# Seventh chunk of a code search: one image's norm, its kernels and its diagonals run back to back, and its taps are spread from the middle of the second step

## The chip, the core and the metric

The kernel runs on one core of a Trainium2 chip. The metric is the device time of one execution in microseconds. Five engines work side by side: PE (TensorE, matmuls), DVE (VectorE), ACT (ScalarE), POOL (GpSimd) and SP (SyncE, which issues DMAs here). Each takes its own instructions in order and waits on semaphores that the others raise.

## The reference, cut to what matters

```python
x = x + _L0_conv_ref(_gn(x), ...)
x = x + _L1_conv_ref(_gn(x), L1_conv_codebook)
x = x + _L2_conv_ref(_gn(x), L2_conv_Wk, L2_conv_bk)
x = x + _L3_conv_ref(_gn(x), ...)

def _L1_conv_ref(z, codebook):
    d = jnp.sum(z_flat ** 2, axis=1, keepdims=True) + jnp.sum(codebook ** 2, axis=1) - 2.0 * jnp.matmul(z_flat, codebook.T)
    idx = jnp.argmin(d, axis=1)
    z_q = codebook[idx].reshape(B, H, W, C)
    ...
def _L2_conv_ref(x, Wk, bk):
    pooled = x.mean(axis=(2, 3))
    kern = jax.nn.relu(pooled @ Wk.T + bk)
    kern = kern.reshape(b * c, 1, K, K)
    ...
```

`x` holds two images of 128 channels and 48 by 48 pixels. The part that matters here is the second line, a nearest-code search over 8192 codes, and the third, which normalizes an image in groups of channels, makes a 3 by 3 kernel for each image and channel out of the image's means, and applies it channel by channel (nine taps). The fourth, deformable convolutions, follows.

## The kernel before, in words

The last part of the program, `finale`, runs the search over 4608 pixels in nine chunks of 512 (`n` = 0 to 8). A chunk has four steps (`s`) of 16 units (`k`). In a unit PE makes 128 codes' scores for 512 pixels with three matmuls (lines 1484 to 1486, in one of five PSUM buffers), and DVE folds them into a running maximum (line 1955); the first two units of a step are ACT's (line 1659). PE may only overwrite a buffer once its reader is done, so it runs some units ahead of DVE and no further. After each step PE turns the maxima (`turn`, line 1374, at units 9 and 11 of the next step) and ACT keeps them (line 1595).

Within chunk `n` the previous chunk's pixels get their codes. For each of four groups of pixels DVE finds the best block of codes (`find` and `place_block`, lines 1769 and 1774), POOL gathers that block's codes and multiplies them (lines 2086 and 2098), ACT sums the products (line 1586), DVE picks the code (`fine_find` and `fine_place`, lines 1780 and 1784), and POOL names and fetches it (lines 2106 and 2111). When all four are in, PE turns them (`turn_zq`, line 1394), DVE subtracts (line 1799) and POOL adds the result to `x`.

After six chunks image 0 is whole. The seventh chunk (`n` = `L0` = 6) therefore carries the third part of the reference for image 0 between its units, in `lead` of each engine:

- DVE takes image 0's moments (lines 139 to 143), PE averages them over the channel groups (line 149), DVE forms the variance (`dve_group`, lines 161 to 163), ACT takes its root (line 153), DVE forms scale, shift and the pooled means (`dve_pool`, lines 172 to 177 and 242), and ACT writes the normalized image to `xpad` (line 1626).
- PE makes the kernels out of the pooled means in 18 passes (`pe_kernels`, line 224), and DVE adds the bias and cuts at zero (`dve_kernels`, lines 248 and 249).
- The upper half of the image gets its nine taps on DVE (`upper_tap`, line 259). For the lower half ACT makes nine diagonal matrices (`act_diagonals`, line 264), and PE applies them in 27 taps, nine for each of three groups of rows (`pe_lower_tap`, line 273, each tap two passes); DVE adds each group to `x` (`dve_lower_add`, line 280).

At the chunk's end DVE takes the moments of the new image 0, with which the fourth part begins in the eighth chunk. The order of all this is written by hand, as places (step, unit) in `lead`, `selection` and the tables above them. Units of the seventh chunk are counted below from its second step: unit 0 is the first unit of `s` = 1, unit 16 of `s` = 2, unit 32 of `s` = 3, and unit 47 is the chunk's last.

## Time and profile before

| | |
|---|---|
| median of three runs | 1627.81 us (1625.09 to 1628.43) |
| the profiled execution | 1625.71 us, its span 1623.7 us |
| PE busy | 1203.4 us, 74% |
| DVE busy | 1345.4 us, 83% |
| POOL busy | 1029.8 us, 63% |
| ACT busy | 433.5 us, 27% |
| mean granted TensorE clock | 0.862 |

The span runs from the first to the last instruction of the profiled execution; its own time also holds what lies around that. All stretches below are microseconds from the span's start. A share of busy time is an average over stages that have different limits: the nine chunks of the search lie at about 298 to 795 us, the seventh from about 595 to 673 us, and after 800 us gathers issued by POOL prevail. Beginnings of instructions on one engine stand closer together than their lengths say, as one is read in while the one before it is written out; where a stream is dense, the distance of two beginnings is the price of the first.

### The profile page before, as it was taken

The page shows a single profiled execution, that of the slowest core. Times are in us where ns is not written, and L with a number is a line of the kernel's source. Part 1 is how long each engine was busy: PE and PEld are TensorE (multiplying, and loading weights), DVE is VectorE, ACT ScalarE, POOL GpSimd, SP SyncE. Part 2 cuts the span into 40 slices and gives each one's busy share as a digit, 9 for nine tenths or more (in the row PEclk, how much of TensorE's full clock was granted, in tenths as well). Part 3 has the DMA queues.
Part 4 walks back from the last instruction along what each step waited for, and adds up shares of the span by engine and source line. Part 5 has one row for each costly group of instructions (what it writes and reads, how often), then busy time and mean ns, then how long its engine had stood idle before and what let it go on. Part 6 is the DMA issues. An engine that isn't in the chain of part 4 may idle for free.

```text
span 1623.7 us, 19850 instructions
## 1 busy us (share of the span) xinstructions
PE 1203.4 (74%) x6050; PEld 751.4 (46%) x6094; DVE 1345.4 (83%) x1880; ACT 433.5 (27%) x1363; POOL 1029.8 (63%) x983
## 2 busy tenths in 40 slices
PE   5889998799999988888846686576565566546565
PEld 2455555344444444444445454454444344434444
DVE  5578898799999997898868889997788777888776
ACT  1241000124434433343356231231112211111112
POOL 6179798713444432346677677777777777777773
PEclk9899999899999998999968787797777877767777
DMA  5051000021121111054566797687777878777764
GB/s 171 14 169 42 1 0 3 13 58 35 57 58 47 56 27 33 20 172 134 154 217 189 218 289 209 210 269 231 247 210 229 249 230 249 209 239 209 211 209 145
DMA packets 111102, 232.65 MB, mean 143 GB/s; under 512 B 14676, under 2 KB 60500, under 8 KB 110748
## 3 DMA queue, kind: packets, MB, share of 16 engines
q0 software_dynamic: 58176, 191.30, 39.2%
q1 hardware_dynamic: 52828, 40.17, 7.8%
q8 instruction: 47, 0.77, 0.2%
q14 instruction: 51, 0.42, 0.1%
HBM read 205.15 MB, written 26.26 MB: 143 GB/s over the span
## 4 chain that ended last, share of the span: by engine, by line
POOL 30%; PE 18%; issue 17%; DVE 14%; ACT 2%; DMA 1%; DVEq 0%; another core or an unknown queue 0%; POOLq 0%; ACTq 0%
POOL code_region L2195 12%; POOL max_region L2195 6%; POOL late_region L2195 6%; POOL early_region L2195 6%; DVE max_region L1955 4%; PE score L1486 2%; PE score L1485 2%; PE score L1484 2%; PE lead_score L1485 2%; PE lead_score L1486 2%; PE lead_score L1484 2%; DVE lead_score L290 1%; DVE best L1769 1%; PE score L1525 1%; PE turn_ps L1374 1%
## 5 line engine op out<-in xcount | busy, mean ns | idle before, releaser
L2195 POOL DMA_INDIRECT code_region<-corners,lead_region x252 | 241.7, 959 | 79.3 <-issue 74.9
L1955 DVE SCALAR_TENSOR_TENSOR max_region<-score,nc,max_region 128x512 f32<-128x512 f32 x324 | 232.1, 740 | 34.9 <-PE score L1486 32.8
L772 POOL TENSOR_TENSOR prod_acc<-prod_acc,prod_pool 128x768 f32<-128x768 f32 (+8 forms) x118 | 172.0, 1458 | 59.0 <-DVE prod_pool L747 50.3
L2195 POOL DMA_INDIRECT early_region<-corners,lead_region x136 | 128.7, 947 | 41.3 <-issue 41.1
L1525 PE MATMUL score<-ident,code_region 128*128 128x128 f32 x540 | 96.8, 341 | 75.7 <-DVE code_region L2008 69.6
L2195 POOL DMA_INDIRECT max_region<-corners,lead_region x130 | 123.2, 948 | 41.3 <-issue 38.7
L2195 POOL DMA_INDIRECT late_region<-corners,lead_region x126 | 119.8, 951 | 42.5 <-issue 37.8
L1955 DVE SCALAR_TENSOR_TENSOR max_region<-lead_score,nc,max_region 128x512 f32<-128x512 f32 x180 | 132.1, 740 | 8.1 <-PE lead_score L1486 7.6
L2086 POOL DMA_INDIRECT late_region<-code_rows,block_id x35 | 36.3, 1038 | 148.8 <-DVE block_id L1774 82.3
L1525 PEld LDWEIGHTS score<-ident,code_region 128*128 128x128 f32 x540 | 79.1, 177 | 93.1 <-DVE code_region L2008 85.2
L2004 DVE TENSOR_TENSOR lead_score<-lead_score,code_region 128x768 f32<-128x768 f32 x78 | 75.3, 966 | 38.1 <-DMA code_region<-corners,lead_region 34.9
L1595 ACT COPY max_region<-turn_ps 128x512 f32<-128x512 f32 x72 | 42.2, 586 | 194.6 <-PE turn_ps L1374 194.6
L747 DVE TENSOR_TENSOR prod_pool<-spread,xpad 128x768 f32<-128x768 f32 (+8 forms) x118 | 90.1, 789 | 3.7 <-PE spread L670 3.0
L692 PE MATMUL y_ps<-prod_pe,w_scale 128*128 128x96 f32 (+7 forms) x360 | 89.3, 371 | 0.0
L1586 ACT ACTIVATE late_region<-late_region 128x129 f32<-128x129 f32 x280 | 82.6, 299 | 21.5 <-POOL late_region L2098 14.3
L2098 POOL TENSOR_TENSOR late_region<-late_region 128x1032 f32<-128x1032 f32 x32 | 70.8, 2214 | 23.2 <-DMA late_region<-code_rows,block_id 22.4
L1525 PE MATMUL score<-ident,early_region 128*128 128x128 f32 x310 | 50.6, 319 | 43.4 <-DVE early_region L2008 32.6
L1709 ACT COPY code_region<-score 128x384 f32<-128x384 f32 x72 | 34.4, 478 | 177.3 <-PE score L1525 171.5
L670 PE MATMUL spread<-wta,sel_a 108*128 x352 | 74.6, 315 | 6.8 <-DVE prod_pool L747 3.1
L747 DVE TENSOR_TENSOR prod_pe<-spread,xpad 128x752 f32<-128x752 f32 (+7 forms) x92 | 56.8, 629 | 25.0 <-PE spread L670 24.4
L2008 DVE TENSOR_TENSOR code_region<-lead_score,code_region 128x768 f32<-128x768 f32 x78 | 74.7, 957 | 2.7
L1503 PE MATMUL turn_ps<-code_region,max_region 128*128 128x256 f32 x216 | 69.5, 470 | 5.4 <-ACT code_region L1709 5.4
(298 smaller groups left out, 3088.2 us busy)
## 6 DMA issues: line engine op xcount, KB each, us to landing
corners<-lead_region SPq DMA_DIRECT2D x72, 192.0 KB, 4.4
corners<-lead_region SPq DMA_DIRECT2D x8, 576.0 KB, 6.8
code_rows<-codes_n SPq DMA_DIRECT2D x8, 516.0 KB, 3.9
codes_t<-in_codes_t SPq DMA_DIRECT2D x8, 512.0 KB, 3.7
codes_n<-in_codes SPq DMA_DIRECT2D x8, 512.0 KB, 4.0
code_region<-corners,lead_region POOLq DMA_INDIRECT x252, 3.7
x<-in_x SPq DMA_DIRECT2D x2, 1152.0 KB, 6.7
out<-x SPq DMA_DIRECT2D x4, 576.0 KB, 4.1
```

The source lines that it names most:

```text
L670: mm = pe.matmul(to, sel[:, kk, :], v, start=True, stop=True)
L692: mm = pe.matmul(dst, w_scale[:, o["i"] + 1, :], src.rearrange("p (r w) -> p r w", r=rows), start=False, stop=last, skip_group_check=True)
L747: dve.tensor_tensor(to, w, v, ALU.mult).then_inc(prod_ready, 1)
L772: pool.tensor_tensor(to, to, v, ALU.add).then_inc(pooled, 1)
L1503: mm = pe.matmul(yps, w_tap[j // B][:, 3 * g + k, :], turned_x[g][:, k, :], start=g + k == 0, stop=g + k == 4)
L1525: mm = pe.matmul(tps[g][:, k * P:(k + 1) * P], quad(T, 3 * g + k)[:, c * P:(c + 1) * P], ident, start=c == low, stop=c == CORNERS - 1, is_ ...
L1586: act.activation(v, v, ACT.Identity, accum_out=fine[:, u, j:j + 1]).then_inc(summed, 1)
L1955: dve.scalar_tensor_tensor(r, score[SLOT[k]], nc2[:, m:m + 1], r, ALU.add, ALU.max).then_inc(dve_took, 1)
L2004: return dve.tensor_tensor(upper_ps, bc(w[:, k, 0:2], P), q[:, k, 0:2], ALU.mult)
L2008: dve.tensor_tensor(q[:, k, 2:4], upper_ps, q[:, k, 2:4], ALU.add).then_inc(halved, 1)
L2098: pool.tensor_tensor(v, v, zb, ALU.mult).then_inc(multiplied, 1)
L2195: pool.indirect_dma_start(quad(T, k), None, table[j].rearrange("n s c -> n (s c)"), bass.IndirectOffsetOnAxis(index[j % B][:, at:at + 1], 0))\
```

## The change

Image 0's path through the seventh chunk is moved forward. On PE the averaging stands one unit earlier (after unit 12 instead of 13 of the first step) and the kernels after unit 3 of the second step instead of 6. On DVE `dve_group` stands after unit 11 of the first step instead of 15, `dve_pool` after unit 14 of the first step instead of unit 3 of the second, and `dve_kernels` after unit 5 instead of 11; the search for the first two groups' blocks keeps its places. ACT's root is parted from the rest (`act_root`) and stands in the first step, and the diagonals stand right behind the image's normalization, ahead of the maxima's copies and the sums. PE's lower taps begin at unit 9 instead of 16 and take three units of every four instead of each, so they end at unit 43 instead of 42; the sums are added at units 22, 34 and 45 instead of 26, 35 and 44. DVE's nine upper taps stand at units 11 to 41 instead of 18 to 45. The third and fourth `find` stand at units 14 and 25 instead of 16 and 26, and the last `fine_find` at unit 42 instead of 41. POOL's and SP's instructions keep their order. No instruction is added or removed.

```diff
--- before.py
+++ after.py
@@ -148,9 +148,12 @@
         pe.wait_ge(self.moments_ready, use + 1)
         pe.matmul(ps, gmat, self.mv[:], start=True, stop=True).then_inc(self.group_ready, 1)
 
-    def act(self, act, use):
+    def act_root(self, act, use):
         act.wait_ge(self.var_ready, use + 1)
         act.sqrt(self.tmp[:], self.var[:]).then_inc(self.rooted, 1)
+
+    def act(self, act, use):
+        self.act_root(act, use)
         act.wait_ge(self.affine, use + 1)
 
     def dve_group(self, dve, use, ps):
@@ -1098,7 +1101,9 @@
     BY_ACT = 2
     BY_DVE = NPR - BY_ACT
     UNITS = NPX * STEPS * NPR
-    LOWER_FROM, LOWER_ADDED = 0, (10, 19, 28)
+    LOWER_AT = [9 + 4 * i // 3 for i in range(NCH // 2 * TAPS)]
+    LOWER_ADDED = 22, 34, 45
+    UPPER_AT = 11, 14, 18, 21, 24, 28, 31, 37, 41
     TURN_AT = 9, 11
     Z_TURN_AT = 12
     SPILLED = range(1, EARLY)
@@ -1442,12 +1447,13 @@
             def lead(n, s, k):
 
                 at = n - L0, s, k
-                if at == (0, 0, 13):
+                if at == (0, 0, 12):
                     depthwise.pe_norm(pe, 0, lead_ps)
-                if at == (0, 1, 6):
+                if at == (0, 1, 3):
                     depthwise.pe_kernels(pe, 0, lead_ps)
-                tap = (s - 2) * NPR + k - LOWER_FROM
-                if n == L0 and 0 <= tap < NCH // 2 * TAPS:
+                unit = (s - 1) * NPR + k
+                if n == L0 and unit in LOWER_AT:
+                    tap = LOWER_AT.index(unit)
                     r, t = tap // TAPS, tap % TAPS
                     if tap == TAPS:
                         pe.wait_ge(zt_ready, L0)
@@ -1621,13 +1627,15 @@
             def lead(n, s, late):
 
                 at = n - L0, s, late
+                if at == (0, 0, True):
+                    depthwise.norm.act_root(act, 0)
                 if at == (0, 1, False):
-                    depthwise.norm.act(act, 0)
+                    act.wait_ge(depthwise.norm.affine, 1)
                     act.activation(inner(0), x[:, 0, :].rearrange("p (r w) -> p r w", w=W), ACT.Identity,
                                    bias=depthwise.norm.shift[:], scale=depthwise.norm.scale[:])\
                         .then_inc(depthwise.applied, 1)
+                    depthwise.act_diagonals(act, ident, diag)
                 if at == (0, 1, True):
-                    depthwise.act_diagonals(act, ident, diag)
                     act.wait_ge(ends_stored, 16 * 2 * JOBS)
                 if at == (1, 0, False):
                     norm_.act(act, 0)
@@ -1880,18 +1888,17 @@
                 if at == (0, 0, 10):
                     dve.wait_ge(x_added, 1 + 2 * EARLY)
                     depthwise.norm.dve_moments(dve, x[:, 0, :])
-                if at == (0, 0, 15):
+                if at == (0, 0, 11):
                     depthwise.norm.dve_group(dve, 0, lead_ps[:, 0:ImageNorm.PS])
-                if at == (0, 1, 3):
+                if at == (0, 0, 14):
                     depthwise.dve_pool(dve, 0)
-                if at == (0, 1, 11):
+                if at == (0, 1, 5):
                     depthwise.dve_kernels(dve, 0, lead_ps)
-                for t, when in enumerate(((0, 2, 2), (0, 2, 6), (0, 2, 8), (0, 2, 12), (0, 2, 15),
-                                          (0, 3, 5), (0, 3, 8), (0, 3, 10), (0, 3, 13))):
-                    if at == when:
-                        depthwise.upper_tap(dve, t)
+                unit = (s - 1) * NPR + k
+                if n == L0 and unit in UPPER_AT:
+                    depthwise.upper_tap(dve, UPPER_AT.index(unit))
                 for r, when in enumerate(LOWER_ADDED):
-                    if at == (0, 2 + when // NPR, when % NPR):
+                    if n == L0 and unit == when:
                         depthwise.dve_lower_add(dve, r, lower_ps[r])
                 if at == (0, 3, 15):
                     dve.wait_ge(depthwise.done[0], TAPS)
@@ -1920,7 +1927,7 @@
                 if n in SPILLED:
                     finds, fines, subtract = ((0, 12), (1, 2), (2, 1), (3, 1)), ((2, 5), (2, 10), (3, 10), (4, 9)), (5, 5)
                 elif n == L0:
-                    finds, fines, subtract = ((0, 12), (1, 2), (2, 0), (2, 10)), ((2, 4), (2, 13), (3, 4), (3, 9)), (3, 15)
+                    finds, fines, subtract = ((0, 12), (1, 2), (1, 14), (2, 9)), ((2, 4), (2, 13), (3, 4), (3, 10)), (3, 15)
                 else:
                     finds, fines, subtract = ((0, 12), (1, 2), (1, 8), (2, 1)), ((2, 4), (2, 9), (3, 3), (3, 8)), (3, 15)
                 at = {(s, k + i): (part, n, u) for u, (s, k) in enumerate(finds) for i, part in ((0, find), (1, place_block))}
```

On DVE, from the first `find` of the chunk to the reciprocal with which `dve_pool` begins; before:

```order
L1769 MAX best<-max_region 128x8 [waits maxima_kept_193]
L1955 SCALAR_TENSOR_TENSOR max_region<-score,nc_35,max_region 128x512 [waits dve_took_191,score_ready_189]
L1774 MAX_INDEX block_id<-best,max_region 128x8 [waits max_done_199]
L1955 SCALAR_TENSOR_TENSOR max_region<-score,nc_35,max_region 128x512 [waits dve_took_191,score_ready_189] x2
L161 COPY n_group<-lead_score 128x2 [waits group_ready_19]
L162 TENSOR_TENSOR n_var<-n_group 128x1 [waits norm_step_17]
L163 SCALAR_TENSOR_TENSOR n_var<-n_group,n_var 128x1 [waits norm_step_17]
L1955 SCALAR_TENSOR_TENSOR max_region<-score,nc_35,max_region 128x512 [waits norm_step_17,act_took_190,score_ready_189]
L1769 MAX best<-max_region 128x8
L1955 SCALAR_TENSOR_TENSOR max_region<-score,nc_35,max_region 128x512 [waits act_took_190,score_ready_189]
L1774 MAX_INDEX block_id<-best,max_region 128x8 [waits max_done_199]
L172 RECIPROCAL n_scale<-n_tmp 128x1 [waits rooted_21]
```

and now, from the score that follows the moments:

```order
L1962 SCALAR_TENSOR_TENSOR max_region<-lead_score,nc_35,max_region 128x512 [waits norm_step_17,dve_took_191,score_ready_189]
L164 COPY n_group<-lead_score 128x2 [waits group_ready_19]
L165 TENSOR_TENSOR n_var<-n_group 128x1 [waits norm_step_17]
L166 SCALAR_TENSOR_TENSOR n_var<-n_group,n_var 128x1 [waits norm_step_17]
L1962 SCALAR_TENSOR_TENSOR max_region<-lead_score,nc_35,max_region 128x512 [waits norm_step_17,dve_took_191,score_ready_189]
L1777 MAX best<-max_region 128x8 [waits maxima_kept_193]
L1962 SCALAR_TENSOR_TENSOR max_region<-score,nc_35,max_region 128x512 [waits dve_took_191,score_ready_189]
L1782 MAX_INDEX block_id<-best,max_region 128x8 [waits max_done_199]
L1962 SCALAR_TENSOR_TENSOR max_region<-score,nc_35,max_region 128x512 [waits dve_took_191,score_ready_189]
L175 RECIPROCAL n_scale<-n_tmp 128x1 [waits rooted_21]
```

Three folds of scores, one `find` and one `place_block` that stood ahead of the reciprocal now stand behind `dve_pool`, and `dve_group` stands ahead of the first `find`.

On ACT, from the second step's two scores to the diagonals (lines 264 and 267); before:

```order
L1659 ACTIVATE max_region<-lead_score,nc_35 128x512 [waits score_ready_189,runs_turned_192]
L1659 ACTIVATE max_region<-lead_score,nc_35 128x512 [waits score_ready_189]
L153 ACTIVATE n_tmp<-n_var 128x1 [waits var_ready_20]
L1626 ACTIVATE xpad<-x,n_shift,n_scale 128x48x48 [waits affine_ready_22]
L1595 COPY max_region<-turn_ps 128x4x128 [waits runs_turned_192,found_200] x2
L1586 ACTIVATE late_region,fine<-late_region 128x129 [waits multiplied_205]
L1586 ACTIVATE late_region,fine<-late_region 128x129 x7
L264 ACTIVATE early_region<-ident,kern 128x128 [waits kernels_done_29]
L264 ACTIVATE early_region<-ident,kern 128x128 x8
```

and now:

```order
L153 ACTIVATE n_tmp<-n_var 128x1 [waits var_ready_20]
L1667 ACTIVATE max_region<-lead_score,nc_35 128x512 [waits score_ready_189,runs_turned_192]
L1667 ACTIVATE max_region<-lead_score,nc_35 128x512 [waits score_ready_189]
L1634 ACTIVATE xpad<-x,n_shift,n_scale 128x48x48 [waits affine_ready_22]
L267 ACTIVATE early_region<-ident,kern 128x128 [waits kernels_done_29]
L267 ACTIVATE early_region<-ident,kern 128x128 x8
L1601 COPY max_region<-turn_ps 128x4x128 [waits runs_turned_192,found_200] x2
L1592 ACTIVATE late_region,fine<-late_region 128x129 [waits multiplied_205]
L1592 ACTIVATE late_region,fine<-late_region 128x129 x7
```

The diagonals now wait for the kernels ahead of the two copies and of the eight sums that stood ahead of them.

On DVE at the end of the chunk, from the last `fine_place` (`fine_id`) to the subtraction (`late_region<-z_ps,late_region`); before:

```order
L1784 MAX_INDEX fine_id<-fine_best,fine 128x8 [waits sel_step_207]
L259 SCALAR_TENSOR_TENSOR x<-xpad,kern,x 128x1152 [waits tap_done_27]
L1955 SCALAR_TENSOR_TENSOR max_region<-lead_score,nc_35,max_region 128x512 [waits dve_took_191,score_ready_189] x2
L280 TENSOR_TENSOR x<-lead_score,x 128x384 [waits lower_taps_ready_31]
L1955 SCALAR_TENSOR_TENSOR max_region<-score,nc_35,max_region 128x512 [waits dve_took_191,score_ready_189]
L259 SCALAR_TENSOR_TENSOR x<-xpad,kern,x 128x1152 [waits tap_done_27]
L1955 SCALAR_TENSOR_TENSOR max_region<-score,nc_35,max_region 128x512 [waits dve_took_191,score_ready_189] x2
L1799 TENSOR_TENSOR late_region<-z_ps,late_region 128x512 [waits x_added_211,zq_turned_209]
```

and now:

```order
L1792 MAX_INDEX fine_id<-fine_best,fine 128x8 [waits sel_step_207]
L1962 SCALAR_TENSOR_TENSOR max_region<-lead_score,nc_35,max_region 128x512 [waits dve_took_191,score_ready_189]
L1962 SCALAR_TENSOR_TENSOR max_region<-score,nc_35,max_region 128x512 [waits dve_took_191,score_ready_189]
L283 TENSOR_TENSOR x<-lead_score,x 128x384 [waits lower_taps_ready_31]
L1962 SCALAR_TENSOR_TENSOR max_region<-score,nc_35,max_region 128x512 [waits dve_took_191,score_ready_189] x2
L1807 TENSOR_TENSOR late_region<-z_ps,late_region 128x512 [waits x_added_211,zq_turned_209]
```

Between the last code's place and the subtraction there were two upper taps, a lower sum and five folds; now there are a lower sum and four folds.

## Rows read from the trace of the kernel before

**Rows 1.** Page of before, part 4: the chain that ended last, by engine

```profile
POOL 30%; PE 18%; issue 17%; DVE 14%; ACT 2%; DMA 1%; DVEq 0%; another core or an unknown queue 0%; POOLq 0%; ACTq 0%
```

**Rows 2.** Chain of waits, 550 to 860 us: start, length, what

```profile
612.21 3.97 PE lead_score L224 x18
...
628.72 1.62 PE lead_score L273 x2
...
634.26 0.65 PE lead_score L273 x2
...
635.56 0.65 PE lead_score L273 x2
...
672.65 0.60 DVE late_region L1799
...
804.05 0.51 POOL code_region L2195
```

**Rows 3.** Waits of DVE, 597 to 676 us: total, times, longest

```profile
DVE max_region L1955 <- PE score L1486: 11.9, 11, 3.9
DVE max_region L1955 <- PE lead_score L1486: 1.5, 4, 0.5
```

**Rows 4.** Waits of PE, 597 to 677 us (same columns)

```profile
PE lead_score L224 <- DVEq L244: 3.7, 1, 3.7
...
PE lead_score L273 <- ACT early_region L264: 2.6, 1, 2.6
```

**Rows 5.** Windows: length, busy time by engine (x instructions), then PEclk (granted clock)

```profile
612.21:621.30 9.09, 8.85 (x32) 6.32 (x34) 4.32 (x6) 2.15 (x2) 5.05 (x4) 0.50 0.20 58
632.16:666.44 34.28, 34.12 (x138) 18.29 (x140) 29.67 (x48) 10.47 (x54) 12.77 (x11) 1.00 0.12 35
```

**Rows 6.** Timeline of DVE in the seventh chunk: start, length, instruction, idle before

```profile
606.27 0.15 DVE L161 COPY n_group<-lead_score 128x2 f32<-128x2 f32 x1
...
607.02 0.75 DVE L1955 SCALAR_TENSOR_TENSOR max_region<-score,nc,max_region 128x512 f32<-128x512 f32 x1 [0.21 <-DVE n_var L163]
...
607.68 1.22 DVE L1769 MAX8 best<-max_region 128x8 f32<-128x1024 f32 x1
...
608.82 0.73 DVE L1955 SCALAR_TENSOR_TENSOR max_region<-score,nc,max_region 128x512 f32<-128x512 f32 x1
...
609.47 0.08 DVE L1774 MATCH_VALUE_LOAD block_id<-best,max_region 128x8 f32 x1
...
610.67 0.14 DVE L172 RECIPROCAL n_scale<-n_tmp 128x1 f32<-128x1 f32 x1
...
612.23 0.75 DVE L1955 SCALAR_TENSOR_TENSOR max_region<-lead_score,nc,max_region 128x512 f32<-128x512 f32 x1 [0.22 <-DVE pooled L242]
...
623.21 0.15 DVE L248 TENSOR_TENSOR kern<-lead_score,bk 128x9 f32<-128x9 f32 x1
...
666.16 1.40 DVE L259 SCALAR_TENSOR_TENSOR x<-xpad,kern,x 128x1152 f32<-128x1152 f32 x1
...
672.57 0.68 DVE L1799 TENSOR_TENSOR late_region<-z_ps,late_region 128x512 f32<-128x512 f32 x1
```

**Rows 7.** Timeline of ACT: the nine diagonals

```profile
625.85 2.73 ACT L264 ACTIVATE early_region<-ident,kern 128x128 f32<-128x128 f32 x9
```

**Rows 8.** Timeline of PE at the end of the chunk

```profile
671.00 0.66 PE L1394 MATMUL z_ps<-ident,late_region 128*128 128x128 f32 x4 [1.37 <-DMA late_region<-in_codes,code]
```

**Rows 9.** Timeline of DVE and POOL, eighth chunk: last place, fetch, subtraction

```profile
732.39 0.16 DVE L1784 FIND_INDEX8 fine_id<-fine_best,fine 128x8 uint32<-128x8 f32 x1
...
732.63 0.19 POOL L2106 TENSOR_TENSOR code<-block_code,fine_id 128x1 uint32<-128x1 uint32 x1 [1.54 <-DVE fine_id L1784]
...
737.49 0.69 DVE L1799 TENSOR_TENSOR late_region<-z_ps,late_region 128x512 f32<-128x512 f32 x1 [0.94 <-PE z_ps L1394]
```

**Rows 10.** Timeline of POOL in the seventh chunk

```profile
654.40 2.21 POOL L2098 TENSOR_TENSOR late_region<-late_region 128x1032 f32<-128x1032 f32 x1
...
666.33 1.28 POOL L2106 TENSOR_TENSOR code<-block_code,fine_id 128x1 uint32<-128x1 uint32 x1 [3.86 <-DVE fine_id L1784]
```

## The prediction

> **What bounds the kernel now.** I read the chain of waits first, on the page and then from 550 to 860 us. On the page POOL holds 30% of it, PE 18% and DVE 14% [rows 1]. In the seventh chunk the chain never touches POOL: it runs through PE's kernels (612.21, 3.97 long), the first lower tap (628.72), tap after tap (634.26, 635.56 and so on), then DVE's subtraction (672.65), and through the last two chunks to POOL's gathers from 804.05 [rows 2]. So what this chunk loses or gains should reach the end. Next I read the waits of DVE and of PE inside the chunk. DVE stands 11.9 + 1.5 = 13.4 us for scores [rows 3]. PE, which owes those scores, itself stands 3.7 us ahead of the kernels, for the pooled means, and 2.6 us ahead of the first tap, for the diagonals [rows 4]. The clock is the third reading: from 612.21 to 621.30, behind the longer of the two pauses, the granted clock is 0.50, the lower level of 1.2 GHz, and at 632.16 to 666.44 it is 1.00 [rows 5]. So the chunk is bound by PE: it waits twice, works half a step at half speed, and then has the 27 lower taps crowded into its last two steps while DVE idles.
>
> **Removed and added work: none.** Every instruction is still there, so nothing is won but idle time. POOL's and SP's orders are unchanged, and no DMA passes another; all that changes for the gathers is when their indices appear. I work out when PE makes its first lower tap, then when it has made its last score, then when DVE can subtract.
>
> **Term 1, kernels earlier.** Ahead of the reciprocal there are now three folds, one `find` and one `place_block` fewer. By distances of beginnings a fold is 0.66 (607.02 to 607.68), a `find` 1.14 (to 608.82), a `place_block` 1.20 (609.47 to 610.67), while `dve_group` (606.27 to 607.02) and the scale chain (610.67 to 612.23) stay [rows 6]: 3 x 0.66 + 1.14 + 1.20 = 4.3 us. The kernels begin at 612.2 - 4.3 = 607.9 instead of 612.21. PE's unit 3 needs the buffer that the fold just ahead of the scale chain frees, at 607.9 - 1.6 = 606.3, and is done by 607.0; so PE waits for the means 0.9 us, not 3.7.
>
> **Term 2, first tap earlier.** The kernels take 3.97 [rows 2] at the clock of 0.50 [rows 5]. I keep that price, as PE still has short pauses ahead of them: they end at 611.9. The half of it would be the price at full clock, and is the lower bound. `dve_kernels` now follows unit 5, so PE owes two units: at half clock 2 x 1.29 = 2.6, until 614.5. One fold with its hand-over (0.9) and two small operations (0.5) bring 615.9. ACT then makes the diagonals, 2.73 [rows 7], and the first tap starts at 618.7 instead of 628.72. In the trace ACT began them only at 625.85, 2.6 us after DVE began on the kernels at 623.21 [rows 6], because two copies and eight sums stood ahead. Those now stand behind; the sums feed a `fine_find` at unit 20, and they end near unit 12, so that delay costs nothing. Bounds: if PE kept its full clock, DVE's own list from 607.9 (five folds, a `find`, a `place_block`, the two small operations: 6.1) would be last and the tap would start at 616.8; if units 6 to 9 also ran at half clock, at 620.5.
>
> **Term 3, PE from the first tap to its last score.** A unit with a tap is 635.56 - 634.26 = 1.30, 0.65 of it the tap [rows 2]. The window from 632.16 holds 26 units, 25 taps and three turns, which leaves 0.42 for a turn [rows 5]. From the first tap PE still has 38 units (10 to 47), 27 taps and five turns: 27 x 1.295 + 11 x 0.65 + 5 x 0.42 = 44.2 us, to 662.9. The same sum for before (31 units, 27 taps, four turns, from 628.72) gives 668.0, where the trace shows the last score done at 671.00 - 1.37 = 669.6 [rows 8]; the 1.7 left is clock lost behind the 2.6 us pause, at half a microsecond for each at half speed. The pause ahead of the new first tap is at most 2.2, and nothing if the clock has been low until then, so I charge the lost clock once, in term 2, not twice. PE gains 669.6 - 662.9 = 6.7 us. DVE has less to do than PE in these units (34 folds of 0.66, nine taps of at most 1.41, two searches of 2.34, small ones: some 42 us against 44), so PE sets the pace, as now.
>
> **Term 4, the chunk's last code.** DVE's last fold ends about 0.9 behind PE's last score, at 663.8. The code's fetch begins with the last place, behind which four folds and one sum remain, some 3.0 us: the place is at 660.8. The eighth chunk shows the path from place to subtraction, 732.39 to 737.49 = 5.1 [rows 9]. So DVE subtracts at about 665.6, after a new wait of 2 us on DVE, with the moments and the first folds of the eighth chunk queued behind it and PE's turn ahead of it. Before, the place stood ahead of 6.4 us of taps, folds and a sum (666.16 to 672.57 [rows 6]) that hid this path. The chunk gains 672.57 - 665.6 = **7.0 us**; between the bounds of term 2, with PE at full clock throughout or losing 1.7 more, 8.6 to 4.
>
> One of these prices meets a rule. POOL's naming of the last code took 1.28 next to an upper tap on DVE [rows 10] and 0.19 where none ran [rows 9]. The Trainium skill (SBUF — State Buffer, "Who interferes with whom") says that a DVE instruction with two SBUF inputs and a GpSimd instruction that reads SBUF shut each other out, whoever comes first; the trace agrees in these two rows. Now no tap follows the last place, so I take 5.1 and not 1.1 more; with it the gain would be 5.9.
>
> **The sum.** The profiled execution took 1625.71, so 1618.7 by it; the median of the three runs is 2.1 above it, so 1620.8 by that. I forecast 1620, between the two. A measurement of this kernel tells about 0.2%, 3.3 us, from no change.
>
> **The rivals.**
> - *The clock stays low for longer.* For it: 9.1 us at 0.50 in the trace [rows 5]. Against it: the pauses shrink, and full units follow the kernels sooner. Another such stretch inside the taps would cost 4.5: 1625.3. 10%.
> - *The clock never falls.* The pauses (0.9, then up to 2.2) are shorter than the 3.7 behind which it fell, but it also lost 1.7 behind 2.6. That gives 8.6: 1619.2 by the median, 1617.1 by the profiled execution. 10%.
> - *Taps meet multiplications.* A product of POOL's runs for 2.21 [rows 10]. If an upper tap at its new place comes just behind one, DVE stands up to 2.2 us, twice at most, and the wait of term 4 swallows some: gain 3.5 to 5, 1623 at the median. The Trainium skill's SBUF — State Buffer, in the section named above, would have it so. No row of before shows a tap lengthened. 13%.
> - *The chunk ends sooner but the kernel doesn't*, as POOL or a store bounds the last two chunks. Against it: the chain passes from this subtraction to the gathers on DVE and PE alone [rows 2]. 1627.8. 8%.
> - *Slower.* The taps now begin while PE is just coming back from its pauses, and every fourth unit has none. If that pattern makes the clock fall again and again, half the time from the first tap to the last score would pass at 1.2 GHz: 44.2 / 0.75 = 59, 14.7 more, and 1635. It decides at 14 us of low clock beyond term 2. The Trainium skill (TensorE: Matmul & The Clock Gate, "A second HAM failure mode: psum-queue depth-cycling") tells of a kernel whose short pauses between groups of matmuls made the clock swing like this. The trace speaks against it: in 34.28 us of units, taps and turns PE was busy for 34.12 and kept 1.00 [rows 5]. 4%.
>
> **How the numbers follow.** My forecast has 55%. Faster by over 0.2% are the forecast, the clock that never falls, the taps that meet multiplications and a part (4 of 10) of the longer low clock: 82%. Within 0.2% are the rest of that and the gain that doesn't pass: 14%. Slower: 4%. The range goes from 1616, the best case with a median as low as the profiled execution, to 1625.5, the longer low clock; it leaves out the slow case, the gain lost and about half of the doubt on either edge.
>
> **What would show it.** If the chunk begins where it did, the kernels should begin at about 607.9 (before 612.21), the first lower tap at 618.7 (628.72) and the subtraction at 665.6 (672.57). DVE's waits for scores should fall from 13.4 to about 5, with a wait of 1 to 2 ahead of the subtraction. Wrong would be: diagonals that begin much later than half a microsecond behind DVE's kernels, a clock below 1.00 in most of the tap stretch, upper taps longer than 1.41, or an eighth chunk longer by what the seventh gave.

## The result and the profile after

The changed kernel takes 1618.37 us in the median of seven runs (1613.29 to 1622.61), the kernel before 1627.38 beside it (seven runs, 1625.09 to 1629.8). The ratio is 0.9954, with a 95% interval of 0.9941 to 0.9967: 0.46% faster, between 5 and 10 us. The profiled execution took 1617.55 with a span of 1615.6 (before 1625.71 and 1623.7). The forecast of 1620, faster by over 0.2%, holds.

The seventh chunk begins 1.78 later in this execution than in that of before, so I count from the chunk's own start, which is DVE's first instruction on image 0's moments: 596.98 before, 598.76 after. This is the timeline of DVE in the changed kernel (start, length, instruction, idle before it and what ended the idle; a q behind an engine's name is its sequencer):

```profile
598.76 2.85 DVE L139 BATCH_NORM_STATS2 n_stats<-x 128x6 f32<-128x384 f32 x6
...
608.15 0.15 DVE L175 RECIPROCAL n_scale<-n_tmp 128x1 f32<-128x1 f32 x1
...
615.35 0.16 DVE L251 TENSOR_TENSOR kern<-lead_score,bk 128x9 f32<-128x9 f32 x1
...
660.25 0.16 DVE L1792 FIND_INDEX8 fine_id<-fine_best,fine 128x8 uint32<-128x8 f32 x1
661.24 0.75 DVE L1962 SCALAR_TENSOR_TENSOR max_region<-lead_score,nc,max_region 128x512 f32<-128x512 f32 x1 [0.83 <-PE lead_score L1492]
...
664.76 0.69 DVE L1807 TENSOR_TENSOR late_region<-z_ps,late_region 128x512 f32<-128x512 f32 x1 [0.33 <-PE z_ps L1399]
```

From the moments to the subtraction it is 664.76 - 598.76 = 66.00 us, where it was 672.57 - 596.98 = 75.59 [rows 6]: the chunk is 9.6 shorter. PE's timeline, with ACT's diagonals behind it:

```profile
609.71 2.14 PE L227 MATMUL lead_score<-pooled,wk 128*128 128x1 f32 x18 [0.59 <-DVEq L247]
...
618.69 0.88 PE L276 MATMUL lead_score<-xpad,early_region 128*128 128x384 f32 x2 [0.81 <-ACT early_region L267]
...
664.07 0.66 PE L1399 MATMUL z_ps<-ident,late_region 128*128 128x128 f32 x4 [0.92 <-DMA late_region<-in_codes,code]
```

```profile
615.81 2.74 ACT L267 ACTIVATE early_region<-ident,kern 128x128 f32<-128x128 f32 x9 [4.26 <-DVEq L253]
```

The pause ahead of the kernels is 0.59 instead of 3.7, and the kernels take 2.14 instead of 3.97; the pause ahead of the first tap is 0.81 instead of 2.6 [rows 2, 4]. The diagonals begin 0.46 behind DVE's work on the kernels. Before it was 2.6 [rows 6, 7]. DVE's waits in the changed chunk (total, times, longest):

```profile
DVE max_region L1962 <- PE score L1492: 2.1, 3, 1.6
DVE max_region L1962 <- PE lead_score L1492: 1.6, 3, 0.8
DVE late_region L1807 <- PE z_ps L1399: 0.3, 1, 0.3
```

That is 3.7 for scores where 13.4 stood [rows 3], and 0.3 for the turned codes. The windows (length, busy time of PE, of its weight loads PEld, of DVE, ACT and POOL, then the granted clock, DMA share, GB/s) show the kernels, a stretch behind them, and the whole from the first tap to the last score:

```profile
609.71:611.85 2.14, 2.14 (x19) 2.10 (x20) 2.12 (x3) 1.84 (x1) 0.03 (x1) 1.00 0.75 187
613.00:616.00 3.00, 3.00 (x8) 1.06 (x7) 2.72 (x6) 0.19 (x1) 0.98 (x1) 0.50 0.00 0
618.69:663.15 44.46, 44.25 (x184) 23.20 (x188) 41.04 (x63) 15.29 (x74) 16.28 (x15) 1.00 0.10 29
```

The last row is the one to keep: PE is busy for all but 0.21 us of 44.46, at a granted clock of 1.00.

The page's chain of the changed kernel has the same owners as before [rows 1]:

```profile
POOL 30%; PE 20%; issue 17%; DVE 13%; DMA 1%; ACT 1%; DVEq 0%; POOLq 0%; ACTq 0%
```

In this execution the gain passes to the end nearly whole. The subtraction comes 672.57 - 664.76 = 7.81 sooner, 9.59 less the 1.78 of the later start. The next two subtractions come at 730.36 and 787.43 (before 737.49 and 794.62), 7.1 and 7.2 sooner, and the span ends 8.1 sooner.

### The profile page after: what moved, and what is told of

Same layout as the page of the kernel before. It is cut to its first block, busy times and chain, and to the rows that moved or that the text cites. A ratio compares the mean times of both kernels' runs of the same rounds, so it can differ in the third digit from the quotient of the medians.

```text
span 1615.6 us, 19850 instructions
## 1 busy us (share of the span) xinstructions
PE 1201.3 (74%) x6050; PEld 750.2 (46%) x6094; DVE 1345.0 (83%) x1880; ACT 433.0 (27%) x1363; POOL 1027.3 (64%) x983
## 4 chain that ended last, share of the span: by engine, by line
POOL 30%; PE 20%; issue 17%; DVE 13%; DMA 1%; ACT 1%; DVEq 0%; POOLq 0%; ACTq 0%
POOL code_region L2202 12%; POOL max_region L2202 6%; POOL late_region L2202 6%; POOL early_region L2202 5%; DVE max_region L1962 4%; PE score L1492 3%; PE score L1490 3%; PE score L1491 2%; PE lead_score L1491 2%; PE lead_score L1490 2%; PE lead_score L1492 2%; PE score L1531 1%; DVE lead_score L293 1%; DVE best L1777 1%; PE turn_ps L1379 1%
```

## The experiments

In all of them I read the length of the seventh chunk, from the moments to the subtraction, in the one profiled execution that each has. In the only repeat of one kernel (e0) it came out the same to 0.02 us, while the whole times of one kernel scatter over 5 to 11 us. All the numbers stand together first; the first four columns after the name count from the moments. The waits are those for scores that the trace puts down to PE; e5 and e6 have 0.8 and 1.8 more, for a score too, that it puts down to "remote".

| run | kernels (length) | diagonals | first tap | subtraction | DVE waits for scores | median; ratio to before [95%] |
|---|---|---|---|---|---|---|
| before | 15.23 (3.97) | 28.87 | 31.74 | 75.59 | 13.4 | 1 |
| the change | 10.95 (2.14) | 17.05 | 19.93 | 66.00 | 3.7 | 1618.37; 0.9954 [0.9941, 0.9967] |
| e0 | 10.95 (2.14) | 17.04 | 19.92 | 65.98 | 3.7 | 1616.22; 0.9931 [0.9906, 0.9955] |
| e1 | 10.94 (2.14) | 17.03 | 24.09 | 66.43 | 3.8 | 1620.58; 0.9956 [0.9937, 0.9976] |
| e2 | 15.23 (3.39) | 25.56 | 28.44 | 70.86 | 7.7 | 1623.17; 0.9976 [0.9957, 0.9995] |
| e4 | 10.95 (2.14) | 23.78 | 26.65 | 70.77 | 8.7 | 1621.87; 0.9980 [0.9966, 0.9994] |
| e3 | 10.95 (2.14) | 17.05 | 19.94 | 70.14 | 6.0 | 1621.21; 0.9957 [0.9943, 0.9971] |
| e7 | 10.93 (2.14) | 17.03 | 20.85 | 65.07 | 1.9 | 1618.22; 0.9954 [0.9938, 0.9970] |
| e5 | 10.94 (2.14) | 15.97 | 18.95 | 65.83 | 1.4 | 1619.09; 0.9965 [0.9950, 0.9979] |
| e6 | 10.03 (2.06) | 14.58 | 17.47 | 65.42 | 1.0 | 1617.62; 0.9954 [0.9936, 0.9971] |
| e8 | 10.94 (2.14) | 17.03 | 20.85 | 65.03 | 3.4 | 1618.97; 0.9956 [0.9942, 0.9970] |
| e9 | 10.95 (2.18) | 17.04 | 20.86 | 66.79 | 2.4 | 1618.49; 0.9950 [0.9930, 0.9970] |

### Which part of the change does it

**The change again** (e0, no edit), to see how far a repeat differs.

> The changed kernel once more. The length of the chunk is measured from DVE's first moments instruction to the start of the subtraction: 75.6 us in the trace of before, 66.0 in the trace of the change. If that 66.0 was the rule: 65 to 67 again, and about 0.5% faster than before (1619). If it hung on the clock at the 18 kernel matmuls (2.14 us there, 3.97 in the trace of before), this look may show about 4 us for them and a chunk of 67 to 68.6, the length that the prediction's sum gave.

The chunk repeats to 0.02 us, and the kernels take 2.14 again. The ratio came out lower than the first, and the two intervals overlap.

**Norm, kernels and diagonals early; taps and searches where they were** (e1), against the change:

```diff
-    LOWER_AT = [9 + 4 * i // 3 for i in range(NCH // 2 * TAPS)]
-    LOWER_ADDED = 22, 34, 45
-    UPPER_AT = 11, 14, 18, 21, 24, 28, 31, 37, 41
+    LOWER_AT = range(16, 43)
+    LOWER_ADDED = 26, 35, 44
+    UPPER_AT = 18, 22, 24, 28, 31, 37, 40, 42, 45
...
-                    finds, fines, subtract = ((0, 12), (1, 2), (1, 14), (2, 9)), ((2, 4), (2, 13), (3, 4), (3, 10)), (3, 15)
+                    finds, fines, subtract = ((0, 12), (1, 2), (2, 0), (2, 10)), ((2, 4), (2, 13), (3, 4), (3, 9)), (3, 15)
```

> The early chain alone: norm, kernels and diagonals as in the change, but the lower taps in each unit from 16 on, the upper taps, the sums and the searches where they were before. Theory A (the gain is PE's two pauses and the clock lost behind them; where the taps stand hardly matters): the first lower tap about 22.5 us after the first moments instruction with no wait for diagonals, then 39 to 40 us of PE as before, a chunk of 63 to 67 us, 0.45 to 0.7% faster than before. Theory B (the gain is that the taps are spread and begin early): a chunk of 69 to 73, at most 0.35% faster, with DVE waiting for scores 8 us or more.

The chunk takes 66.43, inside theory A's 63 to 67: 9.2 of the 9.6 us are there without the spread of the taps. The first tap comes 4.2 later than in the change (and 1.6 later than theory A had it), but PE waits for nothing ahead of it. The waits of DVE in this run:

```profile
DVE max_region L1962 <- PE score L1492: 2.6, 6, 0.8
DVE max_region L1962 <- PE lead_score L1492: 1.2, 3, 0.5
```

They come to 3.8, as in the change, and none is longer than 0.8. Where the taps begin is of little weight for the chunk. What the early chain does, e2 and e4 take apart.

**Only the diagonals ahead of the eight sums** (e2), against the kernel before; the call with `None` stands behind ACT's two copies:

```diff
-                if at == (0, 1, True):
+                if at == (0, 1, None):
                     depthwise.act_diagonals(act, ident, diag)
+                if at == (0, 1, True):
                     act.wait_ge(ends_stored, 16 * 2 * JOBS)
...
                         keep(S - 1, h)
+                lead(n, s, None)
```

> The kernel before with one thing moved: ACT makes the diagonals behind the two copies but ahead of the eight sums. Theory A: the diagonals begin about 2.2 us earlier, PE's pause ahead of the first tap falls from 2.6 to about 0.4, and the clock lost behind it (1.7) may come back: a chunk of 71.5 to 73.5 us, 0.13 to 0.25% faster. Theory B: the taps are as crowded as before, so the chunk stays at 74.5 to 75.6 and no difference can be measured.

**The other half** (e4): e1 with the diagonals back behind the two copies and the eight sums.

```diff
-                    depthwise.act_diagonals(act, ident, diag)
                 if at == (0, 1, True):
+                    depthwise.act_diagonals(act, ident, diag)
```

> The kernel of the early chain alone, with one thing put back: ACT makes the diagonals behind the two copies and the eight sums, as before. Theory A (what counts is when PE can make its first lower tap without pausing): kernels still at 10.95 us after the first moments instruction, diagonals at about 23, first tap at 25.5 to 26.5 with a pause of PE of 1 to 2.5, a chunk of 67.5 to 69.5 where the early chain alone had 66.4. Rival (the kernels' date alone counts, the place of the diagonals costs nothing): a chunk of 66 to 67.

The kernels and the first tap in PE's timeline, first of e2, then of e4:

```profile
611.63 3.39 PE L224 MATMUL lead_score<-pooled,wk 128*128 128x1 f32 x18 [3.70 <-DVEq L244]
...
624.84 0.88 PE L273 MATMUL lead_score<-xpad,early_region 128*128 128x384 f32 x2 [0.38 <-ACT early_region L264]
```

```profile
609.41 2.14 PE L227 MATMUL lead_score<-pooled,wk 128*128 128x1 f32 x18 [0.59 <-DVEq L247]
...
625.11 0.88 PE L276 MATMUL lead_score<-xpad,early_region 128*128 128x384 f32 x2 [2.56 <-ACT early_region L267]
```

With the diagonals alone the pause goes and the kernels' does not; with the early chain alone the kernels' pause goes and this one stays as long as it was [rows 4]. Ahead of it the clock is 1.00 and behind it 0.71, in e4's windows:

```profile
622.00:625.00 3.00, 0.55 (x3) 0.06 (x1) 2.85 (x5) 3.00 (x13) 0.00 (x0) 1.00 0.01 3
625.11:628.00 2.89, 2.89 (x7) 1.41 (x9) 0.19 (x1) 1.55 (x6) 1.23 (x2) 0.71 0.08 11
```

In e1 the clock is 1.00 in the 2.9 us from its first tap on. From e4 to e1, one edit, the first tap comes 2.56 sooner, which is the pause, and PE's turn at the chunk's end 4.31 sooner; the other 1.75 is what the slow stretch cost.

Together the runs nearly make a square: neither part 75.59, the diagonals 70.86, the early chain 70.77, both 66.43. (Not quite, as in e2 the diagonals stand behind the two copies and in e1 ahead of them.) Each part is worth 4.7 or 4.8 us alone, and 4.3 or 4.4 beside the other. So the gain in the chunk is two pauses of PE, each with the slow stretch behind it, and they nearly add up. For the diagonals that is shown by the single edit. The early chain was only tried whole; that it acts by the pause ahead of the kernels is read from its rows, 3.70 and 0.59, and which of its moves are needed is not shown. Both theories A missed the chunk's length, e2 by 0.6 below and e4 by 1.3 above: the diagonals' place is worth more than either forecast had. Their rivals (74.5 and more, 67 and less) are out. The times agree as far as they tell anything: 0.9976 and 0.9980 for the halves, 0.9956 for both.

### What the spread of the taps does

**Taps in every unit from the ninth** (e3), against the change:

```diff
-    LOWER_AT = [9 + 4 * i // 3 for i in range(NCH // 2 * TAPS)]
-    LOWER_ADDED = 22, 34, 45
+    LOWER_AT = range(9, 36)
+    LOWER_ADDED = 20, 29, 38
```

> The change, but a lower tap in each unit from 9 to 35 instead of three units of four to 43, and their sums at 20, 29 and 38. Theory A (only PE's total counts): a chunk of 66 to 67.5 us, no slower than the change by more than 0.1%. Theory B (the spread counts: DVE idles while each unit costs PE 1.30 and is left with folds and taps when PE is through): a chunk of 68 to 70, slower than the change by 0.15 to 0.25%, with waits of DVE for scores above 6 us.

**Taps in four units of five, begun two units later** (e7), against the change:

```diff
-    LOWER_AT = [9 + 4 * i // 3 for i in range(NCH // 2 * TAPS)]
-    LOWER_ADDED = 22, 34, 45
+    LOWER_AT = [11 + 5 * i // 4 for i in range(NCH // 2 * TAPS)]
+    LOWER_ADDED = 23, 35, 45
```

> The change with the lower taps from unit 11 on in four units of five (to 43), so that PE need not wait for the diagonals. Theory A (DVE's wait of 1.6 us behind the first tap is lost time): that wait falls under 0.5 and the chunk is 64.8 to 65.8. Rival (PE is the bound from there on, and the taps that stand later are only paid later): 66 to 66.8.

Crowding the taps early costs 4.1 us of chunk, as theory B had it (70.14, at the edge of its 68 to 70). DVE's waits in e3:

```profile
DVE max_region L1962 <- PE score L1492: 4.6, 6, 1.6
DVE late_region L1807 <- PE z_ps L1399: 2.2, 1, 2.2
DVE max_region L1962 <- PE lead_score L1492: 1.4, 3, 0.5
```

and the turn of the codes on PE:

```profile
667.29 1.11 PE L1399 MATMUL z_ps<-ident,late_region 128*128 128x128 f32 x4 [3.65 <-DMA late_region<-in_codes,code]
```

While the taps last PE is too slow for DVE; then DVE, with the time it stood still for, is behind, makes its last place at 663.48 (65.17 from the moments, in the change 61.49), and now PE waits 3.65 for the fetch behind it. In the other direction e7 is 0.9 shorter than the change, inside theory A's 64.8 to 65.8. Its waits are half the change's, but that is not the reason: e8 below has 3.4 us of them and the same length. What went with the 0.9 is PE's pause of 0.81 ahead of the first tap, which e7 does not have; that it is the reason was not tested alone. Thus in this chunk the spread is worth 0.4 us against e1's plain row of taps, which starts later, and 4.1 against the same start without it. It is the early start that needs the spread.

**Beyond the chunk** a part of this goes. Counted from the moments too, the eighth chunk's subtraction comes sooner than before by 3.8 in e2, 5.1 in e4, 8.8 in e1, 7.5 in e3, 8.9 in the change and 8.1 in e0; the ninth's by 2.0, 3.4, 7.3, 6.6, 9.0 and 8.0. The change and e0 are one kernel, so a difference of 1 us tells nothing here. The two pauses' gains still add up at the eighth subtraction. But of e3's loss of 4.1 about 1 is left there, and about 2 at the ninth. These are the eighth subtractions of the change and of e3, 131.60 and 133.05 from the moments:

```profile
730.36 0.68 DVE L1807 TENSOR_TENSOR late_region<-z_ps,late_region 128x512 f32<-128x512 f32 x1
```

```profile
731.36 0.69 DVE L1807 TENSOR_TENSOR late_region<-z_ps,late_region 128x512 f32<-128x512 f32 x1 [0.64 <-PE z_ps L1399]
```

The eighth chunk took 62.91 in e3, at a granted clock of 0.96, and 65.60 in the change, at 0.92. The ninth took 58.6 to 58.9 in e1, e2 and e4, at 0.97, and 57.1 in the change and before, at 1.00. Why the clock differs there is not shown. So the 4.1 is the price in this chunk, not in the kernel.

### Whether the searches that stayed in the chain matter

**The second search behind the kernels** (e5), and **the first one too** (e6); the line is the same, here with the change, e5 and e6:

```diff
-                    finds, fines, subtract = ((0, 12), (1, 2), (1, 14), (2, 9)), ((2, 4), (2, 13), (3, 4), (3, 10)), (3, 15)
+                    finds, fines, subtract = ((0, 12), (1, 6), (1, 14), (2, 9)), ((2, 4), (2, 13), (3, 4), (3, 10)), (3, 15)
+                    finds, fines, subtract = ((1, 6), (1, 9), (1, 14), (2, 9)), ((2, 4), (2, 13), (3, 4), (3, 10)), (3, 15)
```

> The change with the second group's block search behind the kernels (units 6 and 7 instead of 2 and 3), so that none stands between the pooled means and the kernels on DVE. Theory A: diagonals 2.3 us earlier, at about 14.8 after the first moments instruction, PE's pause of 0.8 and DVE's wait of 1.6 behind it gone, first tap at 17.6 to 18.5, a chunk of 64 to 65.5. Rival (DVE's own list bounds this part and only changes its order; the second gather, later by four units, makes POOL's products late): a chunk of 66 to 67.5.

> The change with the first group's search at units 6 and 7 and the second's at 9 and 10, so that the whole chain from the moments to the kernels has only folds between. Theory A: kernels 2.3 us earlier (8.6), diagonals at about 12.5, first tap at 15.5 to 17.5, a chunk of 63 to 65. Rival: PE's pauses ahead of the kernels grow, as fewer buffers come free, and POOL's two gathers and ACT's sums come so late that a fine search waits for them: a chunk of 66 to 69.

The first tap comes 1.0 and 2.5 sooner than in the change, and the chunk gets only 0.2 and 0.6 shorter. Both fall between their two forecasts: the diagonals come at 15.97 in e5 and not at 14.8, the kernels at 10.03 in e6 and not at 8.6. In e6 a new wait stands on DVE instead, of 1.81, which the trace puts down to "remote" and not to an engine of this core:

```profile
607.59 2.26 DVE L1962 SCALAR_TENSOR_TENSOR max_region<-score,nc,max_region 128x512 f32<-128x512 f32 x3 [0.22 <-DVE pooled L245]
611.66 0.75 DVE L1962 SCALAR_TENSOR_TENSOR max_region<-lead_score,nc,max_region 128x512 f32<-128x512 f32 x1 [1.81 <-remote]
```

PE began the score that this fold reads only at 610.81, when the kernels (608.89, 2.06 long) were out of its way; the record of that score's third matmul is missing, which may be why the trace names no engine. I read it so, without a run that tests it: with both searches gone from its list DVE overtakes PE, and the kernels' 2 us on PE come to bound, which the searches had covered. Neither run's time can be told from the change's.

### Taps of DVE beside products of POOL

In e7 the first upper tap took 2.88, and in e5 even 3.14, where 1.41 is its length alone. **The first two upper taps later** (e8), and **the fifth too** (e9), against e7:

```diff
-    UPPER_AT = 11, 14, 18, 21, 24, 28, 31, 37, 41
+    UPPER_AT = 14, 15, 18, 21, 24, 28, 31, 37, 41
+    UPPER_AT = 14, 15, 18, 21, 26, 28, 31, 37, 41
```

> The run with four taps in five units (e7), with only the first two upper taps moved: from units 11 and 14 to 14 and 15, so that the first begins after POOL's second product has ended (in that run it began at 619.86, took 2.88, and the product ran from 619.33 to 621.52). Lock theory: the tap takes 1.41 there, and the 1.47 that it had been lengthened by goes out of the chunk, since DVE, with little left to wait for, sets the pace in that run: 65.07 - 1.47 = 63.6 us from the moments to the subtraction, DVE's waits for scores staying near 1.9. Cover theory (PE sets the pace, and the lengthened tap only took the place of a wait): the tap takes 1.41, the chunk stays at 65.0 to 65.2, and DVE's waits for scores grow from 1.9 to about 3.4. The time in both: the run e7's, within its spread.

> The same (e8), with the fifth upper tap also moved, from unit 24 to 26, past the end of POOL's third product (in e7 it began at 636.88, took 1.78, and the product ran from 635.25 to 637.44). Lock theory: all nine upper taps take 1.40 to 1.41, and the chunk is another 0.4 us shorter than e8's: 63.2. Cover theory: as long as e8's, with 0.4 more of waits for scores on DVE. The time against the kernel before, by either: 0.993 to 0.996.

In e8 all nine taps take 1.40 or 1.41, the chunk stays at 65.03, and DVE's waits for scores grow from 1.9 to 3.4. That is the cover theory to the tenth: the lengthened tap had only taken the place of a wait. e9 agrees with neither. The fifth tap did come clear (1.39), but the seventh then met another of POOL's products, as the timelines of DVE and of POOL show:

```profile
646.41 3.35 DVE L262 SCALAR_TENSOR_TENSOR x<-xpad,kern,x 128x1152 f32<-128x1152 f32 x1
```

```profile
633.08 3.23 POOL L2105 TENSOR_TENSOR late_region<-late_region 128x1032 f32<-128x1032 f32 x1 [2.26 <-DMA late_region<-code_rows,block_id]
...
646.33 2.21 POOL L2105 TENSOR_TENSOR late_region<-late_region 128x1032 f32<-128x1032 f32 x1
```

The tap began 0.08 behind a product and took 1.94 more than alone. From 623 us to the chunk's last fold DVE waited for nothing in this run, so there was no wait to swallow it: the last place came 62.3 behind the moments (in e7 60.6), and the chunk took 66.79, with a wait of 1.25 for the turned codes at its end.

None of e5 to e9 has a time that can be told from the change's. The version with the shortest chunk, e8, gives 1618.97, so the change stands as the best that was measured, e6, e7, e8 and e9 beside it.

## Why the prediction was right

**Term 1, kernels earlier by 4.3: as forecast.** They begin 10.95 behind the moments instead of 15.23, 4.28 sooner. The wait for the means is 0.59, forecast 0.9.

**Term 2, first tap earlier by 10.0: too low, it is 11.8.** The step that failed is "The kernels take 3.97 at the clock of 0.50. I keep that price, as PE still has short pauses ahead of them". They took 2.14 at 1.00: the clock had not fallen behind the pause of 0.59 (it had behind PE's wait of 2.1 for the moments, to 0.54 from 602.30 to 606.00, and was back). Only with the slow kernels gone does DVE's own list bound, which the prediction had as the lower bound of this term, 616.8; with the 1.78 of the later start that is 618.6, and the tap came at 618.69. The clock did fall, behind the kernels (0.50 in the window from 613.00), where DVE's list was the longer way and it cost nothing but a wait of DVE of 1.6 for a score.

**Term 3, PE from first tap to last score in 44.2: as forecast.** It took 44.46. That PE sets the pace here is shown by the 44.25 us busy in that stretch, and by e8 against e7, where DVE got back what its taps had been lengthened by and only waited longer.

**Term 4, the chunk's last code: the 2 us of wait ahead of the subtraction were 0.33.** From the place to the subtraction it took 4.51, where the price from the eighth chunk was 5.1, and the folds behind the place waited 0.83 for PE themselves, so that DVE stood there and not later. (The prediction's own numbers, 663.8 - 3.0 + 5.1, give 665.9 and not its 665.6.) PE's last score is 8.2 us earlier from the moments, forecast 6.7; the rest of the chunk's 9.6 is this shorter end, as before DVE's subtraction came 2.9 behind the last score (672.57 against 669.6) and now comes 1.6 behind it (664.76 against 663.15). The end is no longer PE's or DVE's: the chain that ended last now leaves the taps at 659.7 and runs over the last code's place, its fetch and its turn, as its rows show (start, length, what):

```profile
661.48 2.54 DMA late_region<-in_codes,code
664.07 0.67 PE z_ps L1399 x4
```

Before, it ran over DVE's taps and folds there (666.24 to 672.65).

So the chunk gained 9.6 where 7.0 was forecast, beyond the bound of 8.6 for a clock that never falls. It is nearest to that rival, though the clock did fall, where it did no harm. The path was right, the clock at the kernels was not. The gain was put too small by 1.8 in term 2 and by 1.1 in term 4. That the time of 1618.37 is only 1.6 from the forecast all the same is in part luck, as the forecast already lay 0.8 below what the sum gives from the median of before.

**Taps that meet multiplications** came once in the change: the fifth upper tap (638.13) took 1.97 beside a product. The timelines of DVE and of POOL:

```profile
638.13 1.97 DVE L262 SCALAR_TENSOR_TENSOR x<-xpad,kern,x 128x1152 f32<-128x1152 f32 x1
```

```profile
636.68 2.20 POOL L2105 TENSOR_TENSOR late_region<-late_region 128x1032 f32<-128x1032 f32 x1 [3.24 <-DMA late_region<-code_rows,block_id]
...
649.10 2.85 POOL L2105 TENSOR_TENSOR late_region<-late_region 128x1032 f32<-128x1032 f32 x1 [0.42 <-DMA late_region<-code_rows,block_id]
...
660.49 0.19 POOL L2113 TENSOR_TENSOR code<-block_code,fine_id 128x1 uint32<-128x1 uint32 x1 [4.16 <-DVE fine_id L1792]
```

The tap came second and was 0.56 longer; the product at 649.10 came second behind a tap (648.48) and was 0.65 longer. The last code's naming took 0.19 where it had taken 1.28 [rows 10], as forecast: no tap follows it. The Trainium skill (SBUF — State Buffer, "Who interferes with whom"), which the prediction cited, says that a DVE instruction with two SBUF inputs contends with a GpSimd instruction that reads SBUF, that the shared ports are an exclusive lock, and that the order of issue decides which one is blocked. The trace agrees in these rows, in e9's 3.35 and in its 3.23, a product behind a tap. What the rows add is the price: no more than what is left of the other instruction. The kernel before already had such a meeting, a product of 2.67 at 634.47 behind the tap at 633.68; the prediction had looked for lengthened taps only.

**A clock that stays low, or swings,** did not come: 1.00 from the first tap to the last score, with every fourth unit free of taps. **The gain that doesn't pass** did not come either: 7.8 us at this subtraction, 8.1 at the end. The reason given against it was read too narrowly: between this subtraction and 804 us the chain of the kernel before is not DVE and PE alone, but also holds ACT's sums (2.35 at 701.67), a fetch (3.13 at 733.62) and 3.08 us at 704.38 that the trace puts down to another core or an unknown queue.

## What to carry to other kernels

Where an in-order engine stands still in a chain over several engines, cost the pause together with the slow clock behind it: here 4.3 to 4.8 us of the chunk for a pause of 2.6, or for one of 3.7 brought to 0.59, and the two nearly add. Before work is spread or begun earlier, ask which of two engines that share a few buffers is to be ahead: the taps' earlier start was worth 0.4 us of the chunk here where they were spread, and cost 3.7 where they were not. Then see how much of it is left some chunks on: of the change's 9.6 us 9.0 were, of e3's loss of 4.1 about 2. And when two executions are compared, count from the stage's own start, not from the span's: this stage came out the same to 0.02 us in two executions of one kernel whose search began 4.3 us apart.

## What the runs showed of the hardware that was not expected

The 18 single-column matmuls of the kernels take 2.14 at a clock of 1.00, 3.97 at 0.50 and 3.39 where the clock changed within them (e2). They keep PE busy, but no rise of the clock came with them: before, the clock stays at 0.50 through all 3.97 and for 5 us behind [rows 5]. In the change it was 1.00 during them and 0.50 (1.2 GHz) shortly behind them, though the pause ahead was only 0.59. In every run with that order (the change, e0, e1, e3, e4, e5, e7, e8, e9) the granted clock was 0.83 over the ten microseconds from 12 us behind the moments on, but in e6, where PE had no pause ahead of the kernels, it was 1.00. The 2.1 us that PE waits for the moments, some 7 us sooner, don't decide it: behind them the clock fell in some of these runs (0.86 over the first 12 us) and stayed at 1.00 in e1, e3 and e9, with the same instructions there (and with two more pauses of PE, 0.3 and 1.0, ahead of the 0.59), and it fell behind the kernels in either case. So here it fell behind a pause of 0.59 and these matmuls; whether the pause has a part in it rests on e6 alone, which has its searches elsewhere too.

A tap on DVE and a product on POOL lengthen each other, whichever comes second: taps of 1.41 took up to 3.35 (e9), products of 2.2 up to 3.38 (e3). It cost the chunk nothing where DVE would have waited for PE otherwise (e7 against e8), and was seen with a longer chunk where it wouldn't (e9).

Much of the scatter of the whole time lies ahead of the search. DVE's first fold of the search came at 296.10 to 303.17 over the twelve profiled executions, though no edit touches what stands before it, and the seventh chunk's moments at 594.23 to 600.57, 297.3 to 298.4 behind it. What moves in those 300 us was not looked into. It is not all of it: the change and e0, the same kernel, take 1016.8 and 1019.6 us from the moments to the end of the span, and their eighth chunks 65.60 and 66.40.
